# A leaky step as Prelu on ScalarE, and another order of the work, in a kernel of four graph layers

## What was changed

In the third layer the tile leaky and VectorE's operation on it go. ScalarE applies Prelu with slope 0.2 from chosen into the buffer alpha, and then the sigmoid in place in alpha. The matmul that adds not_first stays. The order of the layer's operations changes on all engines: VectorE sums the output of the batch before (L1166) after the third tile's choice, not after the first's; ScalarE makes the scaled copies ahi first and hhi after the second tile's Prelu; GpSimd makes hlo after the four alo, and starts the load of the adjacency matrix first; TensorE transposes all codes of the next batch before the fourth tile's products. In the first layer nothing but the order changes, on VectorE (shown), and likewise on GpSimd, ScalarE and TensorE (left out): on VectorE the statistics of the next input move behind the third tile's third score, and the copy of the transposed probabilities of tile 1 moves ahead of the low half of k.

```diff
--- before.py
+++ after.py
...
@@ -372,49 +372,49 @@
             masked_scores(b2, 0, 0)
             masked_scores(b2, 0, 1)
             masked_scores(b2, 0, 2)
+            masked_scores(b2, 0, 3)
+            masked_scores(b2, 1, 0)
             if b3 and b3.n < BATCH - 1:
                 reciprocals(b3)
-            masked_scores(b2, 0, 3)
+            masked_scores(b2, 1, 1)
+            masked_scores(b2, 1, 2)
+            evacuate(b2, 0, 1)
+            if b1:
+                low_half(b1, "q", qhi, qlo, w["bqs"][:, 0:1])
+            masked_scores(b2, 1, 3)
+            if b3:
+                divided(b3)
+            masked_scores(b2, 2, 0)
+            masked_scores(b2, 2, 1)
+            evacuate(b2, 1, 1)
+            if b1:
+                low_half(b1, "k", khi, klo, w["bk"][:, 0:1])
+            masked_scores(b2, 2, 2)
+            if b1:
+                mask(b1)
             if b0:
                 dve.wait_ge(x_got[b0.n % 3], 16 * (b0.n // 3 + 1))
                 norm.moments_of(nc, dve, x_tiles(X, b0), b0)
-            masked_scores(b2, 1, 0)
-            masked_scores(b2, 1, 1)
-            masked_scores(b2, 1, 2)
-            masked_scores(b2, 1, 3)
-            evacuate(b2, 0, 1)
-            if b1:
-                low_half(b1, "q", qhi, qlo, w["bqs"][:, 0:1])
-            masked_scores(b2, 2, 0)
-            masked_scores(b2, 2, 1)
-            if b1:
-                low_half(b1, "k", khi, klo, w["bk"][:, 0:1])
-            evacuate(b2, 1, 1)
-            masked_scores(b2, 2, 2)
-            if b3:
-                divided(b3)
             masked_scores(b2, 2, 3)
-            if b1:
-                values(b1)
             evacuate(b2, 2, 1)
             masked_scores(b2, 3, 0)
-            if b1:
-                mask(b1)
+            masked_scores(b2, 3, 1)
+            if b1:
+                values(b1)
             if b0:
                 norm.aggregates(nc, dve, b0)
-            masked_scores(b2, 3, 1)
             masked_scores(b2, 3, 2)
+            masked_scores(b2, 3, 3)
             if b3:
                 outputs(b3)
+            evacuate(b2, 3, 1)
             if b3:
                 dve.wait_ge(s["y_ready"], b3.n + 1)
                 post.moments_of(nc, dve, lambda t: y[:, t * DIM:(t + 1) * DIM], b3)
-            masked_scores(b2, 3, 3)
-            evacuate(b2, 3, 1)
+            if b3:
+                post.aggregates(nc, dve, b3)
             if b2 and b2.n == BATCH - 1:
                 reciprocals(b2)
-            if b3:
-                post.aggregates(nc, dve, b3)
         return lambda t, stages=None: step(found_at(t, LAGS, stages))
 
     def on_act(act):
...
@@ -1063,7 +1063,6 @@
     haT = k.sb("haT", [P, NODES])
     k.at(143.25)
     chosen = k.sb("chosen", [P, 2, NODES])
-    leaky = k.sb("leaky", [P, 2, NODES])
     k.at(151.5)
     alpha = k.sb("alpha", [P, 2, TILES, NODES])
     k.at(142)
@@ -1088,13 +1087,6 @@
     def on_pool(pool):
         def step(found):
             b0, b1, b2, b3 = found
-            if b0:
-                norm.on_pool(nc, pool, b0, s["h_new_ready"], b0.n - 1)
-            if b1:
-                pool.wait_ge(s["hT_ready"], b1.n + 1)
-                pool.wait_ge(s["hhi_ready"], b1.n + 1)
-                nc.gpsimd.tensor_tensor(hlo[:, b1.par, :], hT[:], hhi[:, b1.par, :].bitcast(F32),
-                                        ALU.subtract).then_inc(s["hlo_ready"], 1)
             if b0:
                 if b0.n >= 2:
                     pool.wait_ge(s["adjT_psum"], 4 * (b0.n - 1))
@@ -1103,18 +1095,16 @@
                 pool.dma_start(adj[:, b0.par, :].rearrange("p (t m) -> p t m", m=NODES),
                                adj_in[b0.n:b0.n + 1, :, :].rearrange("b (t p) m -> p (b t) m", p=P)
                                ).then_inc(adj_got[b0.par], 16)
-            if b2:
-                if b2.n == 0:
-                    pool.wait_ge(c["late_got"], c["late_count"])
-                pool.wait_ge(s["h_new_ready"], b2.n + 1)
-                nc.gpsimd.tensor_tensor(by_tile(x_rows(X, b2)), by_tile(x_rows(X, b2)), over_tiles(c["bias2"][:]), ALU.add
-                                        ).then_inc(s["bias_added"], 1)
+            if b0:
+                norm.on_pool(nc, pool, b0, s["h_new_ready"], b0.n - 1)
             if b1:
                 for kd in range(KINDS):
                     u = 4 * b1.n + kd
                     read = (u)
                     if due(read):
                         pool.wait_ge(s["alo_ready"], read)
+                    if kd == 0:
+                        pool.wait_ge(s["hT_ready"], b1.n + 1)
                     nc.gpsimd.tensor_scalar(haT[:], hT[:], w["a"][:, kd:kd + 1], 1.0, ALU.mult,
                                             ALU.mult).then_inc(s["haT_ready"], 1)
                     pool.wait_ge(s["haT_ready"], u + 1)
@@ -1122,6 +1112,17 @@
                     nc.gpsimd.tensor_tensor(alo[:, b1.par, kd, :], haT[:],
                                             ahi[:, b1.par, kd, :].bitcast(F32),
                                             ALU.subtract).then_inc(s["alo_ready"], 1)
+            if b1:
+                pool.wait_ge(s["hT_ready"], b1.n + 1)
+                pool.wait_ge(s["hhi_ready"], b1.n + 1)
+                nc.gpsimd.tensor_tensor(hlo[:, b1.par, :], hT[:], hhi[:, b1.par, :].bitcast(F32),
+                                        ALU.subtract).then_inc(s["hlo_ready"], 1)
+            if b2:
+                if b2.n == 0:
+                    pool.wait_ge(c["late_got"], c["late_count"])
+                pool.wait_ge(s["h_new_ready"], b2.n + 1)
+                nc.gpsimd.tensor_tensor(by_tile(x_rows(X, b2)), by_tile(x_rows(X, b2)), over_tiles(c["bias2"][:]), ALU.add
+                                        ).then_inc(s["bias_added"], 1)
         return lambda t, stages=None: step(found_at(t, LAGS, stages))
 
     def on_dve(dve):
@@ -1146,12 +1147,6 @@
                         dve.wait_ge(s["score_taken"], behind)
                     nc.vector.copy_predicated(chosen[:, t % 2, halves[i]], is_kind[:, kind - 2, cols[i]],
                                               psS[kind - 1][:, halves[i]]).then_inc(s["score_taken"], 1)
-            dve.wait_ge(s["score_taken"], 6 * u + 6)
-            if due(u - 1):
-                dve.wait_ge(s["alpha_ready"], u - 1)
-            nc.vector.scalar_tensor_tensor(out=leaky[:, t % 2, :], in0=chosen[:, t % 2, :], scalar=SLOPE,
-                                           in1=chosen[:, t % 2, :], op0=ALU.mult,
-                                           op1=ALU.max).then_inc(s["leaky_ready"], 1)
 
         def step(found):
             b0, b1, b2, b3 = found
@@ -1160,14 +1155,14 @@
                 norm.on_dve(nc, dve, x_tiles(X, b0), b0)
             if b2:
                 choose(b2, 0)
+            if b2:
+                choose(b2, 1)
+            if b2:
+                choose(b2, 2)
             if b3:
                 dve.wait_ge(s["pv_done"], b3.n + 1)
                 dve.wait_ge(s["bias_added"], b3.n + 1)
                 nc.vector.tensor_tensor(x_rows(X, b3), psO[:], x_rows(X, b3), ALU.add).then_inc(s["x_updated"], 1)
-            if b2:
-                choose(b2, 1)
-            if b2:
-                choose(b2, 2)
             if b2:
                 choose(b2, 3)
             if b1:
@@ -1178,6 +1173,8 @@
                     dve.wait_ge(s["score_psum"], 16 * (b1.n - 1))
                 nc.vector.tensor_scalar(not_first[:, b1.par, :], code, 1.0, -BIG, ALU.not_equal,
                                         ALU.mult).then_inc(s["not_first_ready"], 1)
+                if b1.n >= 1:
+                    dve.wait_ge(s["score_taken"], 24 * b1.n)
                 for kind in range(2, KINDS + 1):
                     last = nc.vector.tensor_scalar(is_kind[:, kind - 2, :], code, float(kind), None, ALU.is_equal)
                 last.then_inc(s["kinds_ready"], 1)
@@ -1194,13 +1191,18 @@
                 act.wait_ge(s["leaky_ready"], u - 1)
             nc.scalar.activation(chosen[:, t % 2, :], psS[0][:], ACT.Copy).then_inc(s["first_taken"], 1)
 
-        def gates(b, t):
+        def rises(b, t):
             if b.n == 1 and t == 0:
                 act.wait_ge(ahead["x_updated"], BATCH)
-            act.wait_ge(s["leaky_ready"], 4 * b.n + t + 1)
+            act.wait_ge(s["score_taken"], 6 * (4 * b.n + t + 1))
             if due(b.n - 1):
                 act.wait_ge(s["pv_done"], b.n - 1)
-            nc.scalar.activation(alpha[:, b.par, t, :], leaky[:, t % 2, :], ACT.Sigmoid
+            nc.scalar.activation(alpha[:, b.par, t, :], chosen[:, t % 2, :], ACT.Prelu, alpha=SLOPE
+                                 ).then_inc(s["leaky_ready"], 1)
+
+        def gates(b, t):
+            act.wait_ge(s["leaky_ready"], 4 * b.n + t + 1)
+            nc.scalar.activation(alpha[:, b.par, t, :], alpha[:, b.par, t, :], ACT.Sigmoid
                                  ).then_inc(s["alpha_ready"], 1)
 
         def codes_of(b, t):
@@ -1219,18 +1221,6 @@
```

(115 more changed lines are left out.)

## The program it belongs to

```python
def _layernorm(x, axis=-1, eps=1e-05):
    m = jnp.mean(x, axis=axis, keepdims=True)
    v = jnp.var(x, axis=axis, keepdims=True)
    return (x - m) / jnp.sqrt(v + eps)
...
    def _L0_gnn_ref(x, adj, Wq, bq, Wk, bk, Wv, bv, Wo, bo, gamma, beta):
...
        attn = jnp.einsum('bhnd,bhmd->bhnm', q, k) * scale
        attn = jnp.where(adj[:, None, :, :] == 0, NEG, attn)
        attn = jax.nn.softmax(attn, axis=-1)
        out = jnp.einsum('bhnm,bhmd->bhnd', attn, v)
        out = out.transpose(0, 2, 1, 3).reshape(Bx, Nx, C)
        out = out @ Wo.T + bo
...
    def _L2_gnn_ref(hidden, adj, a0, a1, a2, a3, bias):
...
        def _leaky(x):
            return jnp.where(x >= 0, x, 0.2 * x)
        h = hidden

        def e_of(a):
            return _leaky(jnp.einsum('bid,bjd->bij', h * a[:, 0], h))
        e0, e1, e2, e3 = (e_of(a0), e_of(a1), e_of(a2), e_of(a3))
        neg_inf = jnp.float32(-jnp.finfo(e0.dtype).max)
        alpha = jnp.where(adj == 1, e0, neg_inf)
        alpha = jnp.where(adj == 2, e1, alpha)
        alpha = jnp.where(adj == 3, e2, alpha)
        alpha = jnp.where(adj == 4, e3, alpha)
        alpha = jax.nn.sigmoid(alpha)
        return jnp.einsum('bij,bjd->bid', alpha, h) + bias
...
    h = jnp.maximum(_layernorm(x, axis=-1), 0.0)
    x = x + _L0_gnn_ref(h, adj, L0_gnn_Wq, L0_gnn_bq, L0_gnn_Wk, L0_gnn_bk, L0_gnn_Wv, L0_gnn_bv, L0_gnn_Wo, L0_gnn_bo, L0_gnn_gamma, L0_gnn_beta)
    h = jnp.maximum(_layernorm(x, axis=-1), 0.0)
    x = x + _L1_gnn_ref(h, adj, L1_gnn_W, L1_gnn_a)
    h = jnp.maximum(_layernorm(x, axis=-1), 0.0)
    x = x + _L2_gnn_ref(h, adj, L2_gnn_a0, L2_gnn_a1, L2_gnn_a2, L2_gnn_a3, L2_gnn_bias)
    h = jnp.maximum(_layernorm(x, axis=-1), 0.0)
    x = x + _L3_gnn_ref(h, adj, L3_gnn_W, L3_gnn_a)
    return x
```

## Where the time went without the edit

| what | value |
|---|---|
| time, median of 3 runs | 986.36 us (985.34 to 987.87) |
| the profiled execution: time, span | 986.73 us, 984.9 us |
| busy share of the span: PE, DVE, ACT, POOL | 87%, 82%, 76%, 66% |
| third layer, 640 to 700 us: PE, DVE, ACT, POOL busy of 60 us | 56.02, 56.28, 38.85, 46.13 us |
| first layer, 200 to 300 us: PE, DVE, ACT, POOL busy of 100 us | 93.34, 86.84, 90.43, 56.78 us |

### Its profile

How to read it: one execution, slowest core, us unless ns; L and a number is a source line. 1 busy time by engine, 2 the same in 40 slices (tenths; PEclk the granted TensorE clock), 3 DMA queues, 4 the chain that set the end, 5 groups by cost and what they waited for, 6 DMA issues and landing times.

```text
span 984.9 us, 20770 instructions
## 1 busy us (share of the span) xinstructions
PE 859.3 (87%) x6148; PEld 671.8 (68%) x6148; DVE 805.4 (82%) x2348; ACT 753.0 (76%) x1685; POOL 652.9 (66%) x1012
## 2 busy tenths in 40 slices
PE   3799999999898987499997988998999999868887
PEld 1566667677666665378786767776777776757786
DVE  2688888888888876599995589999999999868884
ACT  1788889999888985699998576566666666289995
POOL 2125556546455555999998776777687687359995
PEclk9999999999999999799999899999999999979999
DMA  9776667777666561343441211121131130001112
GB/s 162 100 109 98 98 101 122 117 129 114 97 97 98 87 86 23 49 71 54 66 65 24 43 22 22 23 44 23 22 44 22 23 44 0 2 0 34 33 44 65
DMA packets 56894, 61.00 MB, mean 62 GB/s; under 512 B 3024, under 2 KB 44112, under 8 KB 56784
## 3 DMA queue, kind: packets, MB, share of 16 engines
q1 hardware_dynamic: 31440, 34.52, 21.0%
q0 software_dynamic: 25344, 25.17, 18.3%
HBM read 55.48 MB, written 4.19 MB: 61 GB/s over the span
## 4 chain that ended last, share of the span: by engine, by line
PE 58%; DVE 15%; issue 12%; ACT 9%; POOL 4%; DMA 2%; DVEq 0%; SPq 0%; ACTq 0%; POOLq 0%
PE gat_psO L1027 9%; PE att_psT L526 8%; PE kinds_psO L1328 6%; PE kinds_psS L1295 5%; PE kinds_psS L1297 5%; PE kinds_psS L1296 4%; DVE att_score L318 4%; PE gat_psT L984 3%; PE att_psO L542 3%; PE att_psS L511 2%; DVE kinds_not_first L1179 2%; DVE kinds_chosen L1147 2%; PE gat_psR L1000 2%; ACT att_prob L437 2%; PE gat_psW L1005 2%
## 5 line engine op out<-in xcount | busy, mean ns | idle before, releaser
L437 ACT ACTIVATE att_prob<-att_score,att_low 128x512 f32<-128x512 f32 x256 | 182.5, 717 | 37.7 <-DVE att_low L318 37.7
L318 DVE CUSTOM_DVE_ANT_0 att_score<-att_psS,att_away 128x512 f32<-128x512 f32 x256 | 167.7, 679 | 28.0 <-PE att_psS L511 16.3
L526 PE MATMUL att_psT<-all_kept,att_prob 128*128 128x128 f32 x1024 | 147.2, 276 | 9.7 <-DVE att_probT L328 7.8
L526 PEld LDWEIGHTS att_psT<-all_kept,att_prob 128*128 128x128 f32 x1024 | 121.0, 142 | 49.6 <-ACT att_prob L437 23.0
L1147 DVE COPY_PREDICATED kinds_chosen<-kinds_is_kind,kinds_psS 128x256 f32<-128x256 uint16 x384 | 136.5, 440 | 17.0 <-PE kinds_psS L1297 15.7
L446 ACT ACTIVATE att_probT<-att_psT 128x512 f32<-128x512 f32 x192 | 109.0, 586 | 9.6 <-PE att_psT L526 9.3
L1295 PE MATMUL kinds_psS<-kinds_hhi,kinds_ahi 128*128 128x512 f32 x256 | 115.9, 453 | 0.0
L511 PE MATMUL att_psS<-att_ks,att_qs 96*128 96x512 f32 x256 | 97.5, 455 | 20.5 <-issue 12.5
L1195 ACT ACTIVATE kinds_chosen<-kinds_psS 128x512 f32<-128x512 f32 x64 | 38.3, 598 | 83.8 <-PE kinds_psS L1301 83.8
L1297 PE MATMUL kinds_psS<-kinds_hhi,kinds_alo 128*128 128x512 f32 x256 | 101.7, 397 | 0.0
L1296 PE MATMUL kinds_psS<-kinds_hlo,kinds_ahi 128*128 128x512 f32 x256 | 100.5, 393 | 0.0
(11 more groups left out here) (135 smaller groups left out, 2204.7 us busy)
## 6 DMA issues: line engine op xcount, KB each, us to landing
all_adj<-in_adj POOLq DMA_DIRECT2D x48, 512.0 KB, 5.7
att_qs<-att_qhi SPq DMA_DIRECT2D x32, 256.0 KB, 6.9
att_ks<-att_khi SPq DMA_DIRECT2D x32, 256.0 KB, 7.4
all_x<-in_x SPq DMA_DIRECT2D x16, 256.0 KB, 9.4
att_qs<-att_qlo SPq DMA_DIRECT2D x16, 256.0 KB, 8.7
att_ks<-att_klo SPq DMA_DIRECT2D x16, 256.0 KB, 9.5
out<-all_x SPq DMA_DIRECT2D x16, 256.0 KB, 2.3
all_first<-in_first SPq DMA_DIRECT2D x1, 322.5 KB, 3.2
```

The lines of the kernel that those rows point to most:

```text
L318: nc.vector.tensor_tensor_reduce(score[:, hd, :], psS[:, hd, :], away[:, b.par, nt * NODES:(nt + 1) * NODES], 1.0, FAR, ALU.add, ALU.min, ...
L437: nc.scalar.activation(prob[:, g % 2, hd, :], score[:, hd, :], ACT.Exp, bias=low[:, g % 2, hd:hd + 1], scale=-1.0, accum_out=total[:, b.pa ...
L526: last = nc.tensor.transpose(psT[:, hd % 2, mt, :], prob[:, g % 2, hd, mt * P:(mt + 1) * P], c["ident"])
```

## On the chip

Faster: a run takes 3.1% less time than it did.

| what | before | after |
|---|---|---|
| time, median of 4 runs each | 985.85 us (984.81 to 987.87) | 955.58 us (953.67 to 956.47) |
| ratio after to before, 95% interval | | 0.9688 (0.9666 to 0.9710) |
| profiled execution: time, span | 986.73, 984.9 us | 955.21, 953.2 us |
| third layer: start of the first weight load for the not_first matmul | 558.1 us | 549.5 us |
| last one | 850.0 us | 819.9 us |

The span is 31.7 us shorter. By the two last lines of the table, 8.6 us of it are won ahead of the third layer's products, 21.5 us among them (291.9 us become 270.4) and 1.6 us behind them.

A forecast was written before the change was run, and what follows sets the result against it. The prediction took a third-layer loop through nearly full VectorE and TensorE to set the pace. From 986.4 us it took 8 for the third layer and 6 for the first, giving 972 us, range 956 to 988.

The forecast's parts named there:

- the third layer's term of 0.5 us a turn: Third layer's loop: leaky step's 0.60 us leaves, about 0.25 returns, not_first unsized; 0.5 us a turn, 8 us over 16.
- the right loop: Third layer, VectorE and TensorE: last choice, leaky step, not_first, TensorE's wait, four tiles' products; 18.67 us a turn sets the pace.
- moved transposes: Third layer, TensorE: transposing all codes before the last products puts about 0.25 us a turn back.
- the two sized terms: Third layer's loop: 0.60 us taken out with the leaky step, about 0.25 us put back by transposing codes earlier.
- The ceiling: Third layer: TensorE's wait for not_first limits the gain to at most 1.3 us a turn before TensorE is full.
- VectorE's wait for the high half of k: First layer: 1.8 us a batch; the new order was to win 0.4 us a batch, 6 us over 16.
- Prelu's price: Third layer, ScalarE: Prelu adds about 0.65 us a tile, 2.6 us a batch, with no table load.
- The way to slower: Third layer: ScalarE's copy of the last tile's first product 0.8 us late; with first-layer loss about 993 us; slower 0.11.

## Looking back

### Why the prediction was right in direction and too small in size

**What happened.** The change won 30.3 us (985.85 to 955.58), and 972 had been forecast, with 956 as the lower bound. Faster was right; the gain was more than twice the 14 us forecast, and the time lay just under the range.

**The main cause** is that the leaky step left VectorE. The kernel before with that step alone moved to ScalarE took 967.0 us beside 984.4, a ratio of 0.983, 17 of the 30 us. The first layer's new order alone gave another 8 us (977.9 beside 986.0). What remains, some 5 us by difference, falls to the third layer's new order on top of Prelu; the traces put that at 3.4 us (the third layer's products took 273.8 us with Prelu alone and 270.4 with both). It goes with TensorE's own work, which filled every turn by then and got shorter: the transposes of the codes took 1.61 us a batch in the old order and 1.23 in the new. With the leaky step left on VectorE the same order won nothing in the third layer (294.3 us beside 291.9).

**The step that failed: the third layer's term of 0.5 us a turn.** The forecast found the right loop (last choice, leaky step, not_first, TensorE's products) and took 0.60 us out of it, the time from the leaky step's start to not_first's. It left not_first at 1.77 us, said that it might speed up as GpSimd's work moved and that this couldn't be sized, and took 0.25 us off for moved transposes; the two sized terms give 0.35 us, and it put 0.5. Measured, a turn went from 18.67 to 17.03 us, 1.64 us less. Two of its terms were wrong. not_first, which it counted for next to nothing, fell by 1.09 us to 0.68 us; with the leaky step's 0.60 that is more than the 1.27 us that TensorE had waited, and this wait went whole. And the transposes, a cost of 0.25 us in the forecast, took TensorE 0.38 us less. The wait and the shorter transposes together make up the 1.64 us. Why the transposes take less in the new order is not shown; they took 1.2 us a batch in it with the leaky step left on VectorE too, and 1.6 in the old order with Prelu.

**Why not_first fell.** VectorE's not_first and GpSimd's operations block one another. With one more GpSimd sum put beside it, a sum that nothing reads, not_first rose from 0.68 to 1.45 us and the time by 8.9 us, to 964.5. In three kernels (the one before, the one with Prelu alone and the one with the added sum) not_first ended 0.54 to 0.56 us behind the GpSimd operation beside it in every turn where the two overlapped, whatever its start. The Trainium skill, "SBUF — State Buffer", section "SBUF: two separate sides", calls this an exclusive lock on a pair of ports that VectorE shares with GpSimd, for VectorE's operations in a two-port mode or with two inputs from SBUF: the one that starts first holds it for its whole instruction. The rows agree on who waits: not_first, which started behind an alo, ended 0.54 us behind it, and that alo, which had started behind a leaky step, took 1.72 us, not 1.29; that not_first runs in a two-port mode is not shown by any row. The leaky steps, four a batch and in the same conflict (0.69 us alone, 0.99 on average in the kernel before), had held GpSimd's chain of low halves up (its scalings took up to 1.21 us, and 0.69 or 0.70 without them) until its last operation fell on not_first. Taking them away shortened that chain, and not_first went to 1.16 us with the old order and to 0.68 with the new one, in which GpSimd's last sum ends as not_first starts.

**It could have been sized.** The group of not_first in the trace before gives 662 ns as its shortest and 1769 as its median, and the timeline shows an alo beside it in 12 of the 16 turns. The difference, 1.1 us over 12 turns, is 13 us; as a possible gain it belonged in the sum, up to the limit that TensorE's wait sets.

**The ceiling was right, for the waits.** The forecast said that TensorE's wait of about 1.3 us was all that a turn could win before TensorE is full. With Prelu alone TensorE was full, busy 199.26 us of 200, at a turn of 17.46 us and with not_first still at 1.16 us. The further 0.43 us to 17.03 came for the most part out of TensorE's own work (17.38 us a turn before, 17.03 after), which the ceiling took as fixed; not_first's last step from 1.16 to 0.68 us had next to no wait left to win.

**The first layer: nearly the right size, by the wrong way.** 6 us were forecast from VectorE's wait for the high half of k, and 8 were measured. But 6 of these came with GpSimd's new order alone, the output's statistics and the adjacency load ahead of GpSimd's spreading (980.0 us beside 986.0), with VectorE's wait as long as before (19.3 us in 11 times, 19.4 before). How they are won is only in part known. The load used to be issued 1.7 us ahead of the copies that stack q and k (100.25 and 101.91 us in the trace before), q's high halves landed later for it (6.9 us against 4.9), and TensorE waited at the head of a batch, 8.1 us between 100 and 340 us against 3.3. But in another execution of the kernel before, one of its fastest (980.68 us), these waits were 3.2 us with the load as late as ever; the new order may do no more than hold the kernel at its own best. Which other part of the order gives the remaining 2 us was not tried, and the intervals of the two runs overlap.

**Prelu's price was right.** 0.65 us a tile was forecast and 0.63 measured, and no table load was added: five in both traces. ScalarE had room: it was busy 12.0 us of a turn of 18.67, not 13 as the forecast read it, and is busy 14.0 of 17.03 now.

**The way to slower was real, but small.** The forecast feared that ScalarE's copy of the last tile's first product comes late behind the Prelus. With Prelu alone in the old order it did: the last choice waited 1.35 us for it. In the new order VectorE waits 0.77 us there, for TensorE's product. ScalarE's copy now holds up the first tile's choice instead, by 0.48 us, which costs nothing while TensorE is full.

### What to carry to other kernels

Before pricing an operation that leaves an engine, compare the minimum and the median of its neighbours' durations: a neighbour at twice its minimum beside the other engine's work is a second gain that the operation's own time doesn't show. Between VectorE and GpSimd, look at what runs side by side at the critical moment, and move the one with slack. Once the engine that waited is full, only its own work counts: the last 0.4 us a turn came from TensorE's transposes, not from a shorter wait. And look at the spread between executions of the same kernel before a wait in one trace is put down to a cause.

### What the runs showed of the hardware

VectorE's masked copies weren't slowed by GpSimd's sums: with Prelu alone six of them took 2.10 us beside a scaling and an alo and 2.07 us beside GpSimd's short operations of the normalisation. But an operation that reads and writes 2048 bf16 elements of SBUF, or one with two operands there, ended some 0.55 us behind GpSimd's operation, whatever its start. The conflict goes both ways: an alo that started behind a leaky step took 1.72 us, not 1.29.

The kernel before spread from 980.4 to 991.2 us over 17 runs on one chip; with GpSimd's new order of the first layer, in which the adjacency load is issued earlier, ten runs lay between 978.35 and 981.49. So part of that spread goes with this order; how is not shown.
